# A five-layer gated graph network: TensorE transposes for the first group, its first step split by halves, later V products, three normalisations on ScalarE

## The diff under test

- The first group is normalised into SBUF (`normed`), transposed by four fp32 transposes on PE into ps_agg, and split from there into hT_hl by ScalarE and VectorE, instead of passing through a DMA transpose. Its nat0 halves are made from `normed` afterwards.
- Its from_h is issued as high-high, high-low and low-high passes over the three gates, each with its own wait.
- Ten more transposes of the identity run on PE, around the first group's transposes.
- V of layer 0 alone is computed ahead of step 0; V of layers 1, 2, 3 and 4 are computed at steps 4, 8, 13 and 18 (before: 1 and 2 ahead of step 0, 3 and 4 at steps 3 and 4), all in ps_x.
- Groups 1, 3 and 5 are normalised on ScalarE (four Identity activations with scale rstd and bias -mean*rstd); VectorE makes that bias.
- The order of the loads and of VectorE's, ScalarE's and GpSimd's instructions ahead of step 0 differs: edge_matrix(0) before the normalisation, edge_matrix(1) and agg_low(0) after nat_low(1). The scale arithmetic loses one small multiplication.

```diff
--- before.py
+++ after.py
@@ -149,14 +158,16 @@
         nat_hi_step = [norm_step[g] if g < FIRST_GROUPS else norm_step[g] + 1 for g in range(G)]
         nat_lo_step = [norm_step[g] if g < FIRST_GROUPS else norm_step[g] + 1 for g in range(G)]
         edge_step = [norm_step[g] if g < FIRST_GROUPS else norm_step[g] + 1 for g in range(G)]
-        LATE_V = {3: 3, 4: 4}
+        LATE_V = {1: 4, 2: 8, 3: 13, 4: 18}
+        ACT_NORMS = (1, 3, 5)
+        DVE_NORMS = [g for g in range(1, G) if g not in ACT_NORMS]
         TAIL = 4
         def v_bank(layer):
-            return {0: ps_in, 1: ps_z[1], 2: ps_z[2]}.get(layer, ps_x)
-
-
-        holders = [("norm", g) for g in range(G) if norm_step[g] < 0]
+            return {0: ps_in}.get(layer, ps_x)
+        holders = [("norm", g) for g in range(1, G) if norm_step[g] < 0]
         for step in range(ITEMS + TAIL):
             holders += [("v", v) for v, at in LATE_V.items() if at == step]
             holders += [("norm", g) for g in range(G) if norm_step[g] == step]
...
@@ -215,11 +226,17 @@
                 sp.wait_ge(y_ready, LEAVING.index(k) + 1)
                 sp.dma_start(out_g[g], x_in[g][:, :, :]).then_inc(stored, DMA)
-            for g in range(4):
-                load(g)
+            load_x(0)
+            load_x(1)
+            load_adj(0)
+            load_x(2)
+            load_adj(1)
+            load_x(3)
+            load_adj(2)
+            load_adj(3)
             plan = [(k + 5.0, 3, store, k) for k in LEAVING]
             plan += [(max(k + 3.4, nxt - 2.5), 1, turn_h, k) for nxt, k in comes_back]
-            plan += [(nat_lo_step[g] + (1.7 if g >= EARLY else g * 0.1), 0, turn_h0, g) for g in range(G)]
+            plan += [(nat_lo_step[g] + (1.7 if g >= EARLY else g * 0.1), 0, turn_h0, g) for g in range(1, G)]
             plan += [(max(-0.9, FIRST_AT[g] - 14) + g * 0.01, 2, load, g) for g in range(4, G)]
             for _, _, do, which in sorted(plan, key=lambda p: p[:2]):
                 do(which)
...
@@ -256,16 +273,11 @@
                 g, l = ORDER[k]
                 hl, z = hT_hl[g], ps_z[k % Z_RING]
                 if l == 0:
-                    pe.wait_ge(h0T_loaded[g % NAT0_RING], (g // NAT0_RING + 1) * DMA)
-                    if k == 0:
-                        pe.wait_ge(whh_lo_ready, 1)
-                        pe.wait_ge(v_lo_ready, 1)
+                    pe.wait_ge(h0T_loaded[g % NAT0_RING], turns_into(g))
                 else:
                     pe.wait_ge(h_lo_ready, KEPT_UP_TO[AT[g, l - 1]])
                 if k >= Z_RING:
                     pe.wait_ge(zdiff_ready, k - Z_RING + 1)
-                elif k >= 1:
-                    pe.wait_ge(v_lo_ready, k + 1)
                 product(z, whh_hl, 1, hl, True, False)
                 if k >= 1:
                     pe.wait_ge(r_ready, k)
@@ -274,11 +286,37 @@
                     pe.wait_ge(rhn_ready, k)
                 product(ps_hn, whh_hl, 2, hl, True, True).then_inc(hn_done, 1)
+            def first_turn():
+                for b in range(GRAPHS):
+                    pe.wait_ge(first_normed, b + 1)
+                    last = nc.tensor.transpose(graph(ps_agg, b), graph(normed, b), ident[:, :])
+                last.then_inc(first_turned, 1)
+            def first_from_h():
+                gates = ((ps_z[0], 1), (ps_r, 0), (ps_hn, 2))
+                def weight(i, gate):
+                    return whh_hl[:, i, gate * P:(gate + 1) * P]
+                hl = hT_hl[0]
+                pe.wait_ge(first_hi_ready, 1)
+                pe.wait_ge(whh_hi_ready, 1)
+                for ps, gate in gates:
+                    nc.tensor.matmul(ps[:, :], weight(HI, gate), hl[:, HI, :], start=True, stop=False)
+                pe.wait_ge(first_lo_ready, 1)
+                for ps, gate in gates:
+                    nc.tensor.matmul(ps[:, :], weight(HI, gate), hl[:, LO, :], start=False, stop=False)
+                pe.wait_ge(whh_lo_ready, 1)
+                for ps, gate in gates:
+                    last = nc.tensor.matmul(ps[:, :], weight(LO, gate), hl[:, HI, :], start=False, stop=gate == 2)
+                last.then_inc(hn_done, 1)
             def from_agg(k):
                 l = ORDER[k][1]
                 hl, v = agg_hl[k % 2], v_hl[l]
                 pe.wait_ge(agg_lo_ready, k + 1)
-                if l >= 1 and k == min(AT[g, l] for g in range(G)):
+                if k == min(AT[g, l] for g in range(G)):
                     pe.wait_ge(v_lo_ready, l + 1)
                 product(ps_r, v, 0, hl, False, True).then_inc(r_done, 1)
...
@@ -300,22 +338,30 @@
                     last = nc.tensor.transpose(graph(ps_x, b), graph(hT[g], b), ident[:, :])
                 last.then_inc(out_done, 1)
+            def keep_busy(n):
+                for i in range(n):
+                    nc.tensor.transpose(graph(ps_z[2], i % GRAPHS), ident[:, :], ident[:, :])
             pe.wait_ge(ident_ready, 1)
-            for i in range(WARM_UP):
-                nc.tensor.transpose(graph(ps_r, i % GRAPHS), ident[:, :], ident[:, :])
+            keep_busy(WARM_UP)
             pe.wait_ge(w_loaded, DMA)
             pe.wait_ge(wih_loaded, DMA)
-            for layer in range(3):
-                v_product(layer)
+            v_product(0)
             pe.wait_ge(squares_ready, 3)
             pe.wait_ge(ones_ready, 1)
-            nc.tensor.matmul(ps_hn[:, 0:GATES], ones[:, :], squares[:, :], start=True, stop=True).then_inc(squares_done, 1)
+            nc.tensor.matmul(ps_z[1][:, 0:GATES], ones[:, :], squares[:, :], start=True, stop=True).then_inc(squares_done, 1)
+            keep_busy(6)
+            first_turn()
+            keep_busy(4)
+            first_from_h()
+            pe.wait_ge(first_lo_ready, 1)
             aggregate(0)
             for step in range(ITEMS + TAIL):
                 if step - 3 in LEAVING:
                     output(step - 3)
                 if step < ITEMS:
-                    from_h(step)
+                    if step >= 1:
+                        from_h(step)
                     if step + 1 < ITEMS:
                         aggregate(step + 1)
                     from_agg(step)
@@ -326,11 +372,31 @@
...
         @block.scalar
         def _(act):
             def nat_high(g):
-                act.wait_ge(normed_ready, g + 1)
+                if g == 0:
+                    act.wait_ge(first_normed, GRAPHS)
+                elif g in ACT_NORMS:
+                    act.wait_ge(act_normed, ACT_NORMS.index(g) + 1)
+                else:
+                    act.wait_ge(normed_ready, DVE_NORMS.index(g) + 1)
                 if g >= NAT0_RING:
                     act.wait_ge(agg_done, FIRST_AT[g - NAT0_RING] + 1)
-                    act.wait_ge(h0T_loaded[g % NAT0_RING], (g // NAT0_RING) * DMA)
-                nc.scalar.activation(part(nat0[g % NAT0_RING], HI), ps_x[:, :], ACT.Relu).then_inc(nat0_hi_ready, 1)
+                    if g > NAT0_RING:
+                        act.wait_ge(h0T_loaded[g % NAT0_RING], turns_into(g - NAT0_RING))
+                src = normed if g == 0 else ps_x
+                nc.scalar.activation(part(nat0[g % NAT0_RING], HI), src[:, :], ACT.Relu).then_inc(nat0_hi_ready, 1)
+            def act_normalise(g):
+                i = ACT_NORMS.index(g)
+                act.wait_ge(shift_ready, i + 1)
+                take_x_bank(act, "norm", g)
+                for b in range(GRAPHS):
+                    last = nc.scalar.activation(graph(ps_x, b), x_in[g][:, b, :], ACT.Identity, bias=shift[i % 2][:, b:b + 1],
+                                                scale=rstd[g % STAT_RING][:, b:b + 1])
+                last.then_inc(act_normed, 1)
+            def first_high():
+                act.wait_ge(first_turned, 1)
+                nc.scalar.activation(hT_hl[0][:, HI, :], ps_agg[:, :], ACT.Relu).then_inc(first_hi_ready, 1)
...
@@ -376,19 +443,19 @@
             act.wait_ge(zeroed, 1)
             nc.scalar.activation(table_out[:, :], table_in[:, :], ACT.Sigmoid)
             act.wait_ge(wih_loaded, DMA)
-            square(0, wih[:, :], 0, W3)
+            square(0, wih[:, :], 0, W3, 2.0 ** -14)
             act.wait_ge(w_loaded, DMA)
-            square(1, flat(wt), 2 * W3, L * P)
+            square(1, flat(wt), 2 * W3, L * P, 1.0)
             act.wait_ge(whh_loaded, DMA)
-            square(2, whh[:, :], W3, W3)
-            nat_high(0)
+            square(2, whh[:, :], W3, W3, 2.0 ** -14)
+            first_high()
             act.wait_ge(scale_ready, 1)
             nc.scalar.activation(whh_hl[:, HI, :], whh[:, :], ACT.Copy, scale=scale[:, 0:1]).then_inc(whh_hi_ready, 1)
+            nat_high(0)
+            act_normalise(1)
             v_high(0)
             nat_high(1)
             agg_high(0)
-            v_high(1)
-            v_high(2)
             nat_high(2)
             act.wait_ge(unscale_ready, 1)
             act.wait_ge(bias_ready, 1)
@@ -411,6 +478,8 @@
                         v_high(layer)
```

(78 more changed lines are left out.)

## The program it belongs to

```python
h = relu((x - mean) / sqrt(var + 1e-5))          # over the features
A = (adj != 0)
for l in range(5):
    m = einsum('bnd,de->bne', h, weight[l])
    agg = einsum('bij,bid->bjd', A, m)
    gi, gh = agg @ w_ih.T + b_ih, h @ w_hh.T + b_hh
    r, z = sigmoid(gi_r + gh_r), sigmoid(gi_z + gh_z)
    n = tanh(gi_n + r * gh_n)
    h = (1 - z) * n + z * h
out = x + h * mask
```

## Baseline

| | |
|---|---|
| median of 3 runs | 430.05 us (429.62 to 433.83) |
| profiled execution, its own time | 430.19 us |
| its span | 428.3 us |
| mean granted TensorE clock | 0.954 |
| busy share | PE 89%, DVE 71%, ACT 65%, POOL 73% |

### Its profile

One profiled execution on the slowest core, in us unless ns is written; L12 is line 12 of the kernel. 1 busy time (PEld: TensorE's weight loads), 2 busy tenths in 40 slices (PEclk: granted clock), 3 DMA queues, 4 the chain that ended last, 5 costly groups with the idle time before them and its releaser, 6 DMA issues. The chain is left out here.

```text
span 428.3 us, 6453 instructions
## 1 busy us (share of the span) xinstructions
PE 379.4 (89%) x2176; PEld 194.5 (45%) x2176; DVE 304.1 (71%) x624; ACT 279.4 (65%) x414; POOL 311.9 (73%) x281
## 2 busy tenths in 40 slices
PE   6658899999999999999999999999799699579652
PEld 5323454545454545455555545555354244235221
DVE  3997788888888888888888887666466446536543
ACT  3454677878788887878787878777376336326420
POOL 2247699999999999999999999887466246334332
PEclk9699899999999999999999999999899889989985
DMA  9693246180625445464432434445034315222003
GB/s 240 145 166 61 51 99 137 37 171 2 126 48 96 78 92 81 87 87 82 91 75 50 63 61 62 86 62 111 27 70 78 51 39 109 49 73 52 24 24 98
DMA packets 112639, 34.72 MB, mean 81 GB/s; under 512 B 87648, under 2 KB 112480, under 8 KB 112608
## 3 DMA queue, kind: packets, MB, share of 16 engines
q1 hardware_dynamic: 111888, 33.60, 40.5%
q10 hardware_dynamic: 720, 0.72, 0.6%
HBM read 9.15 MB, written 4.19 MB: 31 GB/s over the span
## 5 line engine op out<-in xcount | busy, mean ns | idle before, releaser
L596 POOL TENSOR_TENSOR hT<-n,d 128x512 f32<-128x512 f32 x80 | 101.6, 1270 | 64.8 <-DVE d L470 64.7
L450 DVE TENSOR_TENSOR agg_hl<-ps_agg,agg_hl 128x512 f16<-128x512 f32 x80 | 55.1, 689 | 80.5 <-ACT agg_hl L337 79.4
L590 POOL TENSOR_TENSOR d<-hT,n 128x512 f32<-128x512 f32 x80 | 104.1, 1302 | 1.6 <-ACT n L354 1.6
L603 POOL TENSOR_TENSOR hT_hl<-hT,hT_hl 128x512 f16<-128x512 f32 x64 | 74.2, 1160 | 23.0 <-ACT hT_hl L361 22.5
L337 ACT CAST agg_hl<-ps_agg 128x512 f16<-128x512 f32 x80 | 46.8, 585 | 62.9 <-PE ps_agg L246 61.9
L354 ACT ACTIVATE n<-t,bih,unscale 128x512 f32<-128x512 f32 x80 | 65.0, 813 | 32.5 <-DVE t L464 32.5
L458 DVE SCALAR_TENSOR_TENSOR t<-ps_hn,bhn,r 128x512 f32<-128x512 f32 x80 | 59.9, 748 | 15.4 <-ACT r L341 11.7
L341 ACT ACTIVATE r<-ps_r,bsum,unscale 128x512 f32<-128x512 f32 x80 | 62.3, 779 | 10.5 <-PE ps_r L253 5.9
L347 ACT ACTIVATE ps_z<-ps_z,bsum,unscale 128x512 f32<-128x512 f32 x80 | 60.0, 750 | 7.7 <-PE ps_z L253 7.2
L464 DVE TENSOR_TENSOR t<-ps_in,t 128x512 f32<-128x512 f32 x80 | 55.4, 692 | 8.3
L470 DVE TENSOR_TENSOR d<-ps_z,d 128x512 f32<-128x512 f32 x80 | 54.6, 683 | 2.9 <-POOL d L590 2.3
(11 more groups left out here) (87 smaller groups left out, 718.4 us busy)
## 6 DMA issues: line engine op xcount, KB each, us to landing
x_in<-in_x SPq DMA_DIRECT2D x16, 256.0 KB, 3.4
adj_in<-in_adj SPq DMA_DIRECT2D x16, 256.0 KB, 4.8
out<-x_in SPq DMA_DIRECT2D x16, 256.0 KB, 2.3
nat<-hT_hl SPq DMA_TRANSPOSE x64, 3.2
wt<-in_weight_t ACTq DMA_DIRECT2D x1, 320.0 KB, 4.4
hT_hl<-nat SPq DMA_TRANSPOSE x16, 3.1
wih<-in_w_ih_t ACTq DMA_DIRECT2D x1, 192.0 KB, 3.2
whh<-in_w_hh_t ACTq DMA_DIRECT2D x1, 192.0 KB, 5.4
```

What stands on the lines that cost most here:

```text
L450: nc.vector.tensor_tensor(agg_hl[k % 2][:, LO, :], ps_agg[:, :], agg_hl[k % 2][:, HI, :], ALU.subtract).then_inc(agg_lo_ready, 1)
L590: nc.gpsimd.tensor_tensor(d_sb[k % 2][:, :], hT[g][:, :], n_sb[k % 2][:, :], ALU.subtract).then_inc(diff_ready, 1)
L596: nc.gpsimd.tensor_tensor(hT[g][:, :], n_sb[k % 2][:, :], d_sb[k % 2][:, :], ALU.add).then_inc(h_ready, 1)
L603: nc.gpsimd.tensor_tensor(hT_hl[g][:, LO, :], hT[g][:, :], hT_hl[g][:, HI, :], ALU.subtract).then_inc(h_lo_ready, 1)
```

## Forecast, written ahead of the run

VectorE and the groups' entry were taken to set the pace before 48 us, gapless TensorE after; +2 (late entry) - 4 (step 3) + 2 (V) - 1.5 (half clock) = -1.5 us, giving 428.5 us, range 424.0 to 432.5.

## Timing with the edit

Change in run time: +6.2%.

The changed kernel takes 457.5 us (median of 4 runs, 455.93 to 458.5) against 429.84 us for the kernel before (median of 4): ratio 1.0622, 95% interval 1.0547 to 1.0697. It is slower by about 28 us, outside the predicted range of 424.0 to 432.5 us. The profiled execution took 458.05 us, with a span of 456.0 us and a mean granted clock of 0.949 (0.954 before).

A forecast was written before the change was run, and what follows sets the result against it.

The forecast's parts named there:

- TensorE has no gap from about 48 us on: From about 48 us: the change wins only by reaching this stretch sooner; every matmul added there costs its full length.
- The late entry of the second group: Before 48 us: second group's low half ends near 19 us, third group's transpose wait 1.5 to 3 us later; +2 us.
- The saving of 4 us at step 3: At step 3: without the V product, which waited 2.9 us for ps_x then ran at half clock, some 4 us less.
- V products in the gapless stretch cost 2 us: After 48 us: V of layers 2 to 4 move in at 0.65 us each, about 2 us more than before.
- Half-clock stretches shortened by 1.5 us: Term of the sum for stretches that TensorE runs at half clock: shortened, giving -1.5 us.
- way to the slower side: Second group's chain and queued loads slip 4 to 5 us, half clock returns at steps 0 and 2: 432 us.

## Review

### Why the prediction was wrong

**The main cause was not in the prediction.** It took over from the kernel before that TensorE has no gap from about 48 us on, and put down for that stretch nothing but three more V products; this is the step that failed. The changed kernel has ten gaps there, 19.1 us of waits in all. Each is VectorE's edge matrix of one of groups 6 to 15 waiting for GpSimd: 3.75 us in place of 1.39 us (0.42 us when GpSimd is idle), after which VectorE's next work, and TensorE's product for ps_hn that needs its bank, come some 1.9 us late (19.1 us in ten, the longest 2.33). It is caused by memory addresses and not by the order of work: the two small tiles of `shift` add 64 bytes per partition between hT and the tiles n and d (16 bytes each, placed 32 bytes apart), and the GpSimd instructions hT <- n,d and d <- hT,n work on all three. With the two new tiles allocated last and not one instruction changed, the changed kernel took 433.2 us in place of 457.5. The kernel before with the two tiles merely allocated there, unused, took 443.0 us in place of 430.0. In the changed kernel a move by 2,048 bytes alone was harmless (433.6 us) and one by 64 bytes alone was not (446.8 us); in the kernel before, 64 bytes ahead of hT, moving all of them together, were harmless too (429.1 us). The ten waits are 19.1 of the 24.3 us that the addresses made. Behind the first of them the granted clock was at its lower level for a while (0.91 of full speed over 60 to 80 us, so 1.8 us). The rest lies mainly behind the last edge matrix, from whose start the span goes on for 174.0 us, against 169.0 in the kernel with both tiles last, one wait of some 2 us included; it was not followed up.

**That VectorE waits for GpSimd could have been read beforehand.** The kernel before had the same instruction at 415 ns at its shortest and 1,385 ns at its median, beside a GpSimd that was busy for 4.71 of 5 us (62 to 67 us). Here such a spread in one form of instruction was a wait inside it: VectorE's instruction ended 0.28 to 0.29 us after a GpSimd instruction both when it took 1.39 us and when it took 3.76. It cost nothing, because TensorE had enough to do for 1.39 us, and so it stood in no list of waits. The Trainium skill, "SBUF — State Buffer", section "Who interferes with whom", says that a VectorE tensor_scalar can enter a two-port mode that contends with GpSimd, and of the two ports that both engines use: "Whoever issues first gets the shared pair for the whole instruction; the other fully blocks". The trace agrees on the wait, and on GpSimd paying when it loses (1.48 us in place of 1.28). It does not agree on the order: VectorE's instruction, begun at 65.15 us, was passed by two GpSimd instructions begun at 66.24 and 67.47 us. By the page's rule it would have ended near 66.7 us (an estimate: 66.28, the end of the first, and 0.42); it ended at 68.91 us.

**The late entry of the second group: right.** The prediction had from_h of the first group near 12 us but the second group's low half near 19 us and the wait for the third group's DMA transpose 1.5 to 3 us later. Measured in the changed kernel: from_h at 11.62 us, low half done at 19.64 us, from_agg at 21.48 us (19.81 before), and the wait ended at 32.86 us (30.99 before). As the prediction said, it was VectorE's edge matrix of the second group, behind that low half, that held TensorE up:

```profile
20.15 0.42 DVE L489 TENSOR_SCALAR edges<-adj_in 128x512 f16<-128x512 f32 x1
20.67 0.26 PE L262 MATMUL ps_agg<-edges,nat 128*128 128x128 f16 x1 [5.95 <-DVE edges L489]
```

**The saving of 4 us at step 3: too large, and none of it in the changed kernel.** The prediction had some 4 us less once the V product, which waited 2.9 us for ps_x and then ran at half clock, was gone from step 3. It is gone, but the wait was really for the sixth group's normalisation and for what stands behind it on ScalarE. In the kernel before (start us, duration us, engine):

```profile
39.56 1.02 POOL L577 TENSOR_TENSOR rstd<-var_eps,minus_half 128x4 f32<-128x4 f32 x1
...
42.97 0.80 ACT L341 ACTIVATE r<-ps_r,bsum,unscale 128x512 f32<-128x512 f32 x1
...
46.75 0.63 PE L251 MATMUL ps_r<-hT_hl,whh_hl 128*128 128x512 f16 x1
...
49.45 0.38 PE L251 MATMUL ps_in<-agg_hl,v_hl 128*128 128x512 f16 x1
```

The product for ps_r at 46.75 us needs the bank that this sigmoid, ended at 43.77 us, had read, so without V it could have come at most 3.0 us sooner, not 4. And the normalisation became later, and slower by moving to ScalarE. Rows of the changed kernel, 41 to 52 us (start us, duration us, engine, and in brackets the idle time and what ended it):

```profile
41.77 1.02 POOL L671 TENSOR_TENSOR rstd<-var_eps,minus_half 128x4 f32<-128x4 f32 x1
42.76 1.30 POOL L693 TENSOR_TENSOR hT<-n,d 128x512 f32<-128x512 f32 x1
42.82 1.25 DVE L518 SCALAR_TENSOR_TENSOR shift<-moment,rstd 128x4 f32<-128x4 f32 x1 [2.09 <-POOL rstd L671]
...
44.11 1.61 ACT L393 ACTIVATE ps_x<-x_in,shift,rstd 128x128 f32<-128x128 f32 x4 [3.12 <-DVE shift L518]
45.76 0.60 ACT L386 ACTIVATE nat<-ps_x 128x512 f16<-128x512 f32 x1
46.25 0.58 ACT L403 CAST agg_hl<-ps_agg 128x512 f16<-128x512 f32 x1
46.38 0.69 DVE L533 SCALAR_TENSOR_TENSOR nat<-ps_x,nat 128x512 f16<-128x512 f32 x1 [0.82 <-ACT nat L386]
46.72 0.79 ACT L407 ACTIVATE r<-ps_r,bsum,unscale 128x512 f32<-128x512 f32 x1
...
47.56 0.61 PE L268 MATMUL ps_r<-hT_hl,whh_hl 128*128 128x512 f16 x1 [3.55 <-ACT r L407]
...
51.51 0.38 PE L268 MATMUL ps_in<-agg_hl,v_hl 128*128 128x512 f16 x1
```

The bias, four columns wide, took 1.25 us (0.16 us in the first such group) and ended at 44.07 us, as GpSimd's hT ended at 44.06: it too seems to have waited for GpSimd. Then come four activations in 1.61 us (VectorE did the normalisation in 1.36), and the low half ends at 47.07 us, where it ended at 43.92 us. ScalarE works in order, so the sigmoid of step 3 stood behind them and TensorE waited 3.55 us for it, then ran the rest of from_h at 0.63 us per product (0.38 at the full clock). The product for ps_in of step 4 began at 51.5 us against 49.5 us before. So the wait of 2.9 us was exchanged for one of 3.55 us, where the sum had -4. Of the 3.7 us by which the sigmoid ended later, 2.2 had been lost when the sixth group's rstd was ready (42.79 against 40.58 us), and 1.5 came on the way from there to the end of the normalisation (2.93 against 1.40 us). With the two new tiles allocated last the wait was 3.06 us, the products behind it ran at 0.38 to 0.39 us, and ps_in of step 4 began at 49.81 us. From the end of the third group's wait to that product it took 16.1 us (33.75 to 49.81), against 18.5 in the kernel before (30.99 to 49.45) and 18.7 in the changed kernel (32.86 to 51.51): where the clock stayed full behind the wait, 2.4 of the 4 us came, and where it did not, none.

**V products in the gapless stretch cost 2 us: right.** With the two new tiles allocated last, a step with V takes 4.98 us and one without 4.33 us: 0.65 us each for the three, 1.95 us.

**Half-clock stretches shortened by 1.5 us: not seen.** The mean granted clock of the first 60 us was 0.89 in the kernel before and 0.89 in the changed kernel; with only the addresses altered it was 0.91 (both tiles last) and 0.86 (only `shift` last).

**The sum without the addresses.** That is the changed kernel with its two new tiles last: 433.2 us, +3.2 against -1.5 in the prediction. In its profile the third group's wait ends 2.8 us later than before (the sum had +2), 2.4 us are won from there to step 4 (the sum had -4, and -1.5 more for the clock), the V products add 1.95 us (+2), and a step with a wait of 0.6 us for `t` adds about 1 us. That makes +3.3; the last edge matrix begins 3.4 us later than before (260.98 against 257.62 us). The prediction's way to the slower side (the second group's chain and the half clock, 432 us) was of this kind too, and 25 us short of what happened.

### What to carry to other kernels

Where VectorE and GpSimd both work from SBUF nearly all the time, read the shortest and the longest time of one form of instruction on either: a spread can be contention that no list of waits shows, and its present size is no bound. Here two new tiles of 16 bytes, put into the middle of the allocations, decided between 433 and 457 us; in such a kernel new small tiles go last, or are padded so that the operands of GpSimd's instructions keep their distances. Look up the addresses in the built kernel: a tile can take more room than its size (32 bytes for 16 here). When a time moves and no instruction seems to explain it, run the old kernel with the new allocations alone and the new kernel with the old ones: two runs settle it. An operation moved to an idle engine that works in order delays all that stands behind it there, and its latency counts where another engine waits for the result at once.

### What the runs showed of the hardware

- A VectorE tensor_scalar from SBUF to SBUF (128x512, fp32 to fp16) takes 0.42 us beside an idle GpSimd, 1.39 us when let in behind one GpSimd tensor_tensor, and 3.75 us when three of them in a row go first. The waiting instruction is shown as running; in both cases it ended 0.28 to 0.29 us after the last of them in the rows shown.
- Which of the two happens depends on where the GpSimd operands lie relative to each other. With n and d at distances from hT that are multiples of 2,048 bytes, all ten were at about 1.39 us in four kernels: the one before, the changed one with its new tiles last, the one with a move by 2,048 bytes, and the one with 64 bytes ahead of hT. With n and d 64 bytes off such a distance, 10, 6 and 6 of ten were at 3.75 us in three kernels, at the same phase to within 0.1 us. Other distances were not tried, nor was it separated which pair of tiles matters (hT_hl moved along with n and d). Why VectorE loses its turn stays open; the traces show only that it does.
- The outcome differs within one run: in the kernel before with the new addresses, groups 7, 9, 10, 12, 14 and 15 took about 3.75 us and 6, 8, 11 and 13 about 1.4.
